# First input of the expert attention prepared in the cross attention's last batches, and heads stored from two tiles in turn

**Profile.** One profiled execution on the slowest core, in us unless ns is written; L12 is line 12 of the kernel. 1 busy time (PEld: TensorE's weight loads), 2 busy tenths in 40 slices (PEclk: granted clock), 3 DMA queues, 4 the chain that ended last, 5 costly groups with the idle time before them and its releaser, 6 DMA issues. The chain is left out here.

```text
span 2946.8 us, 61334 instructions
## 1 busy us (share of the span) xinstructions
PE 2793.5 (95%) x23617; PEld 1987.4 (67%) x23617; DVE 2522.0 (86%) x4174; ACT 1558.7 (53%) x3741; POOL 1404.5 (48%) x1537
## 2 busy tenths in 40 slices
PE   7999999999589999999999999998899999999998
PEld 5777777776355555555555555554788888888887
DVE  7888888887599999999999999996887887887886
ACT  6787777777244545454454545454344343443443
POOL 2443444443267777777777777776022221222222
PEclk9999999999799999999999999999999999999999
DMA  3111111110111111111111111115978788887882
GB/s 116 48 36 52 52 36 48 56 32 25 45 44 46 49 48 45 49 48 48 44 46 48 35 48 45 45 36 162 229 184 200 177 198 189 187 199 173 201 201 64
DMA packets 111266, 267.57 MB, mean 91 GB/s; under 512 B 18176, under 2 KB 63872, under 8 KB 94592
## 3 DMA queue, kind: packets, MB, share of 16 engines
q1 hardware_dynamic: 110976, 263.66, 35.3%
HBM read 211.16 MB, written 35.65 MB: 84 GB/s over the span
## 5 line engine op out<-in xcount | busy, mean ns | idle before, releaser
L111 PE MATMUL b_shared<-expert_weights,b_srcT 128*128 128x512 f16 (+1 forms) x3264 | 740.6, 376 | 40.8 <-DVE b_mixed L1104 27.1
L111 PE MATMUL c_acc<-output_weights,c_scaled 128*128 128x256 f16 x4096 | 680.1, 273 | 0.0
L111 PEld LDWEIGHTS b_shared<-expert_weights,b_srcT 128*128 128x128 f16 x3264 | 305.5, 98 | 396.6 <-DVE b_mixed L1104 47.6
L111 PE MATMUL c_acc<-expert_weights,c_scaled 128*128 128x256 f16 x2048 | 560.3, 274 | 4.7 <-DVE c_scaled L1656 4.7
L1768 ACT CAST c_scaled<-c_gated 128x1024 f16<-128x1024 f32 x256 | 259.1, 1012 | 500.3 <-DVE c_gated L1649 287.2
L1261 ACT ACTIVATE b_probs<-b_pair,b_neg_max 128x256 f32<-128x256 f32 x512 | 239.8, 478 | 481.2 <-DVE b_neg_max L1111 481.2
L317 POOL TENSOR_SCALAR a_probs<-a_probs,a_inv_sum 128x256 f32<-128x256 f32 x512 | 256.4, 519 | 438.5 <-DVE a_inv_sum L380 438.5
L937 POOL TENSOR_TENSOR b_partial<-b_mixed 128x512 f32<-128x512 f32 x256 | 351.2, 1372 | 196.3 <-DVE b_mixed L1104 187.5
L111 PEld LDWEIGHTS c_acc<-output_weights,c_scaled 128*128 128x128 f16 x4096 | 402.1, 98 | 49.5 <-issue 0.5
L1656 DVE TENSOR_TENSOR c_scaled<-c_gated,c_scaled 128x1024 f16<-128x1024 f32 x256 | 312.3, 1220 | 99.7 <-ACT c_scaled L1768 95.3
L1104 DVE TENSOR_TENSOR b_mixed<-b_shared,b_gate 128x512 f32<-128x512 f32 x512 | 347.8, 680 | 7.7 <-PE b_shared L111 7.5
(11 more groups left out here) (139 smaller groups left out, 5064.4 us busy)
## 6 DMA issues: line engine op xcount, KB each, us to landing
expert_weights<-gateT_scratch SPq DMA_DIRECT2D x256, 512.0 KB, 11.7
b_crossed<-b_plain SPq DMA_DIRECT2D x512, 32.0 KB, 1.9
headsT_scratch<-b_headsT SPq DMA_DIRECT2D x64, 256.0 KB, 2.7
expert_weights<-headsT_scratch SPq DMA_DIRECT2D x32, 512.0 KB, 11.9
a_raw_next<-in_b_weights SPq DMA_DIRECT2D x16, 656.0 KB, 3.9
b_raw_next<-in_c_wo SPq DMA_DIRECT2D x16, 512.0 KB, 4.5
a_x_in<-in_x SPq DMA_DIRECT2D x16, 256.0 KB, 3.0
a_ctx_raw<-in_ctxT SPq DMA_DIRECT2D x16, 256.0 KB, 4.2
```

The costliest lines, as they stand in the source:

```text
L111: mm = nc.tensor.matmul(out, lhs(a), rhs(b), start=(first and n == 0), stop=(last and n == len(PASSES) - 1))
```

**Old kernel.**

- time, median of 3 runs: 2948.11 us (2943.24 to 2948.66)
- profiled execution: 2948.55 us
- its span: 2946.8 us
- busy share PE, DVE, ACT, POOL: 95%, 86%, 53%, 48%
- chain that ended last, by engine: PE 16%, DVE 10%, issue 2%, DMA 1%, ACT 1%

**Task.**

```python
x = x + tanh(g_xattn) * cross_attention(layernorm(x), ctx, ctx, mask)   # 16 heads of 64
x = x + tanh(g_ffn) * moe_layer(layernorm(x))

def moe_layer(src):
    q = rope(einsum('bsd,hdp->bhsp', src, Wq))
    k = rope(einsum('bsd,hdp->bhsp', src, Wk))
    v = einsum('bsd,bhse,hedp->bhsp', src, gate(src, Wsel_v), Wv)       # 8 experts, best 2
    o = einsum('bhst,bhtp->bhsp', softmax(q @ k.T / 8), v)
    src = ln(src + einsum('bhsp,bhse,hepd->bsd', o, gate(src, Wsel_o), Wo))
    return ln(src + relu(src @ W1 + b1) @ W2 + b2)
```

**Patch.** The cross attention runs its input preparation once more: in its last two batches it loads the first batch of its own result, takes the moments, normalises, turns and splits it, into the tile that both blocks now share (`inputT`), and stores the normalised rows to `src_dram`. Its last store is no longer waited for at its end, but where the expert attention loads the last batch. In the expert attention all that concerned the first input is gone; the tables of the rotation are loaded ahead of the second input, and the second input's moments and normalising stand later in VectorE's order, after the rotation of step 2. The store of its rows, which stands ahead of the fourth crossing in SyncE's order, waits for that normalising. The heads alternate between two tiles, each with a semaphore.

```diff
--- before.py
+++ after.py
@@ -130,7 +130,7 @@
     return nc.vector.scalar_tensor_tensor(out=dst, in0=src, scalar=scale, in1=high, op0=ALU.mult, op1=ALU.subtract)
 
 
-def phase_cross_attention(nc, t, x, ctxT, mask, g_xattn, g_ffn, x1_dram, w, next_source, next_split):
+def phase_cross_attention(nc, t, x, ctxT, mask, g_xattn, g_ffn, x1_dram, src_dram, w, next_source, next_split):
 
     with ExitStack() as ctx:
         sb, bank, sem = scope(nc, ctx, "a")
@@ -146,7 +146,7 @@
         raw_next = sb("raw_next", [P, DC * CB])
         x_in = sb("x_in", [P, ST, D])
         x_res = sb("x_res", [P, ST, D])
-        x1 = sb("x1", [P, ST, D])
+        x1, x1_stored = t.x1, t.x1_stored
         mask_sb = sb("mask", [P, 2, ST, S])
         ctx_raw = sb("ctx_raw", [P, DC, S])
         ctx_sb = sb("ctx", [P, 2, 2, DC, S], F16)
@@ -154,7 +154,7 @@
         moments = sb("moments", [P, ST, 2])
         rstd = sb("rstd", [P, ST])
         x_norm = sb("x_norm", [P, ST, D])
-        xT = sb("xT", [P, 2, 2, DC, S], F16)
+        xT = t.inputT
         qkT = sb("qkT", [P, 2, 2, 2, S], F16)
         v_sb = sb("v", [P, 2, 2, ST, H * DH], F16)
         probs = sb("probs", [P, 2, 2, ST, S])
@@ -186,7 +186,7 @@
         score_done, masked, exp_done = sem("score_done"), sem("masked"), sem("exp_done")
         turned_done, turned_read = sem("turned_done"), sem("turned_read")
         probs_normed, pv_done, heads_read = sem("probs_normed"), sem("pv_done"), sem("heads_read")
-        summed, residual_done, x1_stored = sem("summed"), sem("residual_done"), sem("x1_stored")
+        summed, residual_done, first_stored = sem("summed"), sem("residual_done"), sem("first_stored")
 
 
 
@@ -194,10 +194,10 @@
 
             i, j = g // PAIRS, g % PAIRS
             names = [("v", 0, j)] if g < 4 else []
+            if j == 4:
+                names.append(("xT", i + 1, 0))
             if i + 1 < B:
-                if j == 4:
-                    names.append(("xT", i + 1, 0))
-                elif j in (2, 3, 5, 6):
+                if j in (2, 3, 5, 6):
                     names.append(("v", i + 1, (2, 3, 5, 6).index(j)))
             return names
 
@@ -231,7 +231,8 @@
         @block.sync
         def _(sp):
             def load_x(i):
-                sp.dma_start(x_in[:], x[i, :, :].rearrange("(t p) d -> p t d", p=P)).then_inc(x_loaded, 16)
+                source = x[i, :, :] if i < B else x1_dram[0, :, :]
+                sp.dma_start(x_in[:], source.rearrange("(t p) d -> p t d", p=P)).then_inc(x_loaded, 16)
 
             def load_ctx(i):
                 sp.dma_start(ctx_raw[:], ctxT[i, :, :].rearrange("(c p) s -> p c s", p=P)).then_inc(ctx_loaded, 16)
@@ -278,9 +279,12 @@
                         sp.wait_ge(masked, H * i)
                         settle(sp, t)
                     load_mask(i + 1)
-                if i + 2 < B:
+                if i + 2 <= B:
                     sp.wait_ge(norm_done, i + 2)
                     settle(sp, t)
+                    if i + 2 == B:
+                        sp.wait_ge(x1_stored, 16)
+                        settle(sp, t)
                     load_x(i + 2)
                 if i > 0:
                     sp.wait_ge(residual_done, i)
@@ -291,10 +295,14 @@
                     sp.wait_ge(next_done, i + 1)
                     settle(sp, t)
                     load_next(i + 1)
+            sp.wait_ge(norm_done, B + 1)
+            settle(sp, t)
+            sp.dma_start(src_dram[0, :, :].rearrange("(t p) d -> p t d", p=P), x_norm[:]).then_inc(first_stored, 16)
             sp.wait_ge(residual_done, B)
             settle(sp, t)
             sp.dma_start(x1_dram[B - 1, :, :].rearrange("(t p) d -> p t d", p=P), x1[:]).then_inc(x1_stored, 16)
-            sp.wait_ge(x1_stored, 16 * B)
+            sp.wait_ge(x1_stored, 16 * B - 16)
+            sp.wait_ge(first_stored, 16)
 
         @block.gpsimd
         def _(pool):
@@ -337,7 +345,7 @@
                 if j == 1 and i + 1 < B:
                     ctx_low(i + 1)
                 normalise_probs(g)
-                if j == 5 and i + 2 < B:
+                if j == 5 and i + 2 <= B:
                     rstd_of(i + 2)
 
         @block.vector
@@ -445,9 +453,9 @@
                         moments_of(1)
                     if g == 2:
                         normalise(1)
-                    if j == 5 and i + 2 < B:
+                    if j == 5 and i + 2 <= B:
                         moments_of(i + 2)
-                    if j == 6 and i + 2 < B:
+                    if j == 6 and i + 2 <= B:
                         normalise(i + 2)
                     if j == 3:
                         split_next(i)
@@ -706,6 +714,9 @@
     t.settled = ctx.enter_context(nc.semaphore("settled"))
     t.order = ctx.enter_context(nc.sbuf_tensor("order", [P, E], F16))
     t.gates_raw = ctx.enter_context(nc.sbuf_tensor("gates_raw", [P, 2], F32))
+    t.x1 = ctx.enter_context(nc.sbuf_tensor("x1", [P, ST, D], F32))
+    t.inputT = ctx.enter_context(nc.sbuf_tensor("inputT", [P, 2, 2, DC, S], F16))
+    t.x1_stored = ctx.enter_context(nc.semaphore("x1_stored"))
     return t
 
 
@@ -725,7 +736,7 @@
         moments = sb("moments", [P, ST, 2])
         rstd = sb("rstd", [P, ST])
         src = sb("src", [P, 2, ST, D])
-        srcT = sb("srcT", [P, 2, 2, DC, S], F16)
+        srcT = t.inputT
         cos_sb, sin_sb = sb("cos", [P, 2 * S]), sb("sin", [P, 2 * S])
         plain = sb("plain", [P, 2, 2 * S])
         crossed = sb("crossed", [P, 2, 2 * S])
@@ -747,7 +758,7 @@
         probs = sb("probs", [P, 2, 2, ST, S])
         neg_max = sb("neg_max", [P, 2, 2 * ST])
         probsT = sb("probsT", [P, 2, 2, 2, ST, S], F16)
-        headsT = sb("headsT", [P, 2, S])
+        headsT = sb("headsT", [P, 2, 2, S])
 
         shared = [bank(f"shared{n}") for n in range(4)]
         pair_ps = [ctx.enter_context(nc.psum_tensor(f"b_pair{n}", [P, 2 * ST * S], F32)) for n in range(2)]
@@ -768,7 +779,7 @@
         turned_done = sem("turned_done")
         pv_done, heads_read = sem("pv_done"), sem("heads_read")
         src_stored = [sem("src_stored0"), sem("src_stored1")]
-        headsT_stored, gateT_stored = sem("headsT_stored"), sem("gateT_stored")
+        headsT_stored, gateT_stored = [sem("headsT_stored0"), sem("headsT_stored1")], sem("gateT_stored")
 
         M = NROT // 2
 
@@ -784,7 +795,7 @@
                     names.append(("xT", i + 2, 0, 0))
             return names
 
-        order = [("xT", 0, 0, 0), ("qk", 0, 0, 0), ("sel", 0, 0, 0)] + [("qk", n, 0, 0) for n in range(1, 4)]
+        order = [("qk", 0, 0, 0), ("sel", 0, 0, 0)] + [("qk", n, 0, 0) for n in range(1, 4)]
         order += [("v", 0, k, st) for k in range(2) for st in range(ST)] + [("xT", 1, 0, 0)]
         for g in range(STEPS):
             values_of = [("v", g + 1, k, st) for k in range(2) for st in range(ST)] if g + 1 < STEPS else []
@@ -823,7 +834,7 @@
                     .then_inc(x_loaded[i % 2], 16)
 
             def store_src(i):
-                sp.wait_ge(norm_done, i + 1)
+                sp.wait_ge(norm_done, i)
                 settle(sp, t)
                 sp.dma_start(src_dram[i, :, :].rearrange("(t p) d -> p t d", p=P), src[:, i % 2])\
                     .then_inc(src_stored[i % 2], 16)
@@ -832,8 +843,8 @@
 
                 sp.wait_ge(heads_read, g + 3)
                 settle(sp, t)
-                sp.dma_start(headsT_dram[g // PAIRS, :, g % PAIRS:g % PAIRS + 2, :], headsT[:])\
-                    .then_inc(headsT_stored, 16)
+                sp.dma_start(headsT_dram[g // PAIRS, :, g % PAIRS:g % PAIRS + 2, :], headsT[:, g // 2 % 2])\
+                    .then_inc(headsT_stored[g // 2 % 2], 16)
 
             def load_next(i):
                 sp.dma_start(raw_next[:], next_source[i, :, :]).then_inc(next_loaded, 16)
@@ -872,16 +883,14 @@
                 if s == 6:
                     space.load_gates(sp, 0, 3)
 
-            load_x(0)
-            load_x(1)
             sp.dma_start(cos_sb[:], rope["cos"]).then_inc(rope_loaded, 16)
             sp.dma_start(sin_sb[:], rope["sin"]).then_inc(rope_loaded, 16)
+            load_x(1)
             sp.wait_ge(crossed_cleared, 2)
             settle(sp, t)
             for g in range(2):
                 cross(g)
             load_next(0)
-            store_src(0)
             cross(2)
             store_src(1)
             cross(3)
@@ -893,10 +902,14 @@
                         store_src(i + 2)
                     ahead = [n for n in ((2,) if PAIRS * i + s == 1 else (i + 3,) if s == 3 else ()) if n < B]
                     for n in ahead:
-                        sp.wait_ge(src_stored[n % 2], 16 * (n // 2))
-                        settle(sp, t)
-                        wait_done(sp, "xT", n - 2, 0, 0)
-                        settle(sp, t)
+                        if n > 2:
+                            sp.wait_ge(src_stored[n % 2], 16 * (n // 2) - (16 if n % 2 == 0 else 0))
+                            settle(sp, t)
```

(49 more changed lines are left out.)

**Forecast.** It took a serial chain, not TensorE's peak or DMA bandwidth, as the bound where the change acts. Sum: -10.1 - 4.8 + 4.3 + 1.5 - 3.8 = -12.9 us, giving 2935 us, range 2929 to 2941.

**Outcome.** About level: a run takes 0.42% less time than it did.

The changed kernel takes 2934.52 us (median of 6 runs, 2932.53 to 2939.09) against 2947.47 us (6 runs, 2943.24 to 2948.66) for the kernel before. The ratio is 0.9958, with a 95% interval of 0.9946 to 0.997, so it is 0.3% to 0.54% faster. The profiled execution took 2934.92 us, its span is 2933.1 us, 13.7 us shorter than before.

A forecast was written before the change was run, and what follows sets the result against it.

The forecast's parts named there:

- the hand-over: Last residual store to the expert attention's first projection: input ready beforehand, so projection starts near 745.5 instead of 755.60; 10.1 us gained.
- an earlier rotation: Start of the expert attention: VectorE adds the first crossed tile without waiting behind the second batch's normalising; 4.8 us gained.
- extra work: Cross attention: added moments, normalising, turn and split, some 3 us of VectorE, cost about 1.5 us of span.
- a later normalising: Expert attention, before the first probabilities are read: second input normalised after the third low part; 4.3 us lost.
- the head tiles: End of the expert attention: two tiles remove ScalarE's 8.0 us of store waits, VectorE's slack hides about half; 3.8 us gained.
- The way to the other side: Four PSUM banks' rotation shifts into a worse rhythm: 0.12 us in each of 128 steps gives back 15 us, about 2950.

**Why the prediction was right.**

The forecast was 2935 us, 12.9 us less than before, and the measured time is 2934.52 us, 12.95 us less. Of the five terms of its sum two were close (10.1 us for the hand-over, measured 10.0, and 4.8 us for an earlier rotation, measured 5.2), one was slightly too large (1.5 us of extra work, measured 1.2), and two were too small (4.3 us lost by a later normalising, measured 5.8, and 3.8 us for the head tiles, measured 5.05). At their measured sizes the five give 13.3 us less. Outside the sum, 3.0 us of luck with TensorE's clock nearly cancelled against 1.7 us lost to the same clock later and 1.1 us lost slowly in the loop. These stretches are of one execution of each kernel; that so many pieces left out of the sum cancelled is luck, and how often the other executions had them is not known.

**The main cause.** 10.0 us of the 13.7 us between the two profiles come from the hand-over of the two attention blocks. From the issue of the cross attention's last store to the expert attention's first projection there were 10.99 us, in which the store landed and the first input was loaded, normalised, turned and split with nothing beside it; now there are 0.95 us. With the last store waited for again, and all else changed, it is 2.54 us, so 1.6 us come from not waiting and 8.4 us from having the input ready. The prediction's term was 10.1 us. With the whole change but a single head tile the kernel took 2940.44 us, 0.32% less than before (0.19% to 0.44%).

**The second cause** is the two head tiles. The prediction took 8.0 us of waits of ScalarE for the heads' store, two of them, and counted 3.8 us, as slack of VectorE would hide about half. Measured are 5.05 us: the last three steps take 28.59 us before and 23.54 us in every kernel with two tiles. The two tiles alone gave 2942.36 us, 0.25% less than before (0.16% to 0.35%). That two tiles remove the waits was right; the reason for the discount was not, and it was too large. With two tiles ScalarE waits 3.1 us for TensorE in the places of the two waits, before the copies and the casts, so that much of the 8.0 us was hidden by TensorE's own work; the wait of ScalarE for VectorE's maxima behind each cast, where a slack of VectorE would show, is 2.42 us in these steps with one tile and with two. With the new input and a single tile these three steps take 30.28 us, 6.7 us more than with two tiles. That the waits stand in the chain could be read from the profile before: the cast that TensorE and VectorE wait for follows each late copy at once (2035.74 and 2036.01; 2054.63 and 2054.89), and the casts were 9.7 and 10.7 us apart instead of 8.2.

**The re-ordering of the second input** was put at 4.8 us gained by an earlier rotation and 4.3 us lost by a later normalising. Both happen, 5.2 and 5.8 us, as two kernels show that differ in this order (and in the head tile, which matters only later). The second term was sized 1.5 us too small. VectorE's normalising took 2.14 us, not the 0.73 us that it takes in its old place, since GpSimd's additions of 1.26 and 0.73 us run beside it (777.68 and 779.02, the normalising from 777.75). By the Trainium skill, "SBUF — State Buffer", section "Who interferes with whom", the two engines share one pair of ports, which a VectorE instruction in a two-port mode or a GpSimd instruction takes for its whole length; the trace agrees, with 2.14 us beside the adds and 0.73 us without. And the eight score turns took 1.91 us, at a granted clock of 0.50 behind an idle stretch of 8.64 us, where 1.5 us were estimated. With the second input put back to its old place the kernel took 2933.52 us, no more than the changed one: the re-ordering gives nothing.

**The extra work in the cross attention** was put at 1.5 us. From the 14th to the last store all four kernels with the extra preparation take 77.6 us, and the old code takes 76.43 us in the profile whose last six matmuls ran at full clock (0.83 us), that of the kernel before with only the two head tiles: 1.2 us. In the profile before, those matmuls ran at half clock (1.46 us; 0.83 us in the changed kernel), which gave 0.6 us back, so that this pair shows 0.56 us.

**What the sum left out.** First, the granted clock in the first 40 us of the expert attention. The same order of work took 37.14 us from the first projection to the first cast in the profile with the first projection at full clock, and 40.11 us in one at half clock (first twelve matmuls 1.48 and 2.74 us, granted clock 1.00 and 0.50), so 3.0 us are luck. Second, a loss of 1.7 us to the clock stands at the end of the first batch. The windows of that stretch, before and then after (the window and its length; busy us of PE, PEld, the weight loads of TensorE, DVE, ACT and POOL; then PEclk, the DMA share and GB/s):

```profile
878.25:880.30 2.05, 2.05 (x6) 0.68 (x7) 2.02 (x5) 2.05 (x9) 1.13 (x2) 0.62 0.00 0
880.30:884.20 3.90, 3.67 (x29) 2.49 (x30) 3.23 (x8) 2.79 (x7) 2.59 (x3) 0.76 0.28 72
```

```profile
866.06:868.10 2.04, 1.92 (x7) 0.57 (x7) 2.00 (x5) 2.04 (x9) 1.12 (x2) 0.72 0.00 0
868.10:873.60 5.50, 5.23 (x26) 3.48 (x27) 3.23 (x8) 2.81 (x7) 4.12 (x4) 0.50 0.29 84
```

TensorE had waited 3.2 us in both, and the granted clock fell in both (0.62 and 0.72 in the first stretch), but in the changed kernel it was at half for the whole second stretch (0.50 against 0.76), 1.6 us more. Two kernels with the same order of work, one with a single head tile and one with the last store waited for, took 88.59 and 89.08 us for these eight steps instead of 90.90 us, so this too is the clock's, not the change's. Third, from step 8 to step 124 every kernel with the new input takes 1143.1 to 1143.3 us, the two without it 1142.0 and 1142.1 us: a loss of 1.1 us that does belong to the change. It comes slowly, with two jumps of about 0.3 us near steps 62 and 94; at the first a single low part of VectorE took 1.08 us instead of 0.80. Its cause is open.

**The way to the other side**, a worse rhythm of the four PSUM banks in each of 128 steps and 2950 us, did not come: the loop lost 1.1 us in 116 steps, 0.01 us each, where 0.12 us were named.

**What to carry to other kernels.**

At a hand-over between two blocks, read the stretch from the last store to the first useful matmul as a chain of its own: what only needs the first batch can be prepared in the last batches of the block before, for 1.2 us of extra span where it saved 8.4 us, and the last store need not be waited for there if its reader waits (1.6 us). Moving a step behind a waiting neighbour frees the neighbour, but the step's own consumers stand in the same queues: count both (5.2 us gained, 5.8 us lost). A store issued right behind large prefetches at the end of a phase can need a second tile there even if one tile is enough for all the steps before.

**What the runs showed of the hardware.**

- The same work met TensorE's clock in different states: the first twelve matmuls after the hand-over took 1.48 us (granted clock 1.00) in one profile and 2.74 us (0.50) in two others with the same idle stretch of 1.83 us before them. By the Trainium skill, "TensorE: Matmul & The Clock Gate", section "What's actually happening", the gate's window runs free of the kernel, so that the point of a change of clock differs between runs; the traces agree, with 37.14 and 40.11 us for the same work, and it moves a comparison of two profiles of this kernel by up to 3 us.
- The heads' store of 256 KB landed in 2.7 us in the median of 64; the two that ScalarE waited for, each issued right behind two loads of 512 KB and one of 1 MB, took 8.7 and 10.3 us. With two tiles the slowest took 9.8 us in the changed kernel; only nobody waited for it.
- Two normalising instructions of VectorE (128x256, float32) took 2.14 us beside additions of GpSimd and 0.73 us without them.
- The time up to the cross attention's 14th store spread from 666.4 to 669.8 us over six profiles, while the 77.6 us from there to its last store repeat within 0.01 us in the four kernels with the extra preparation.
